# Moving, splitting and reassigning the work that a change of query block needs

### What is the reference?

```python
# N = 4096 rows, D = 512 columns, H = 8 heads of F = 64; adj is 4096 x 4096
def _L0_gnn_ref(h, adj, W, a):
    hp = jnp.einsum('nd,hdf->hnf', h, W)
    f_src = jnp.einsum('hnf,hf->hn', hp, a_src)
    f_dst = jnp.einsum('hnf,hf->hn', hp, a_dst)
    e = jax.nn.leaky_relu(f_src[:, :, None] + f_dst[:, None, :], ALPHA)
    att = jax.nn.softmax(jnp.where(adj[None] > 0, e, NEG_FILL), axis=-1)
    out = jnp.einsum('hij,hjf->hif', att, hp)
    return jax.nn.elu(jnp.transpose(out, (1, 0, 2)).reshape(N, H * F))
def _L1_gnn_ref(x1, x2, v, adj):
    # q, k, vv: x1, x2, v cut into 8 heads of 64; q times SCALE
    scores = jnp.where(adj > 0, jnp.einsum('hnd,hmd->hnm', q, k), NEG_FILL)
    out = jnp.einsum('hnm,hmd->hnd', jax.nn.softmax(scores, axis=-1), vv)
    return out.transpose(1, 0, 2).reshape(n, -1)
x = _layernorm(x + _L0_gnn_ref(x, adj, L0_gnn_W, L0_gnn_a), axis=-1)
x = _layernorm(x + _L1_gnn_ref(x, L1_gnn_x2, L1_gnn_v, adj), axis=-1)
```

### What does the change do?

Seven of the eight heads' columns are added to `x` one slot earlier, and their statistics are taken there too; only the last 64 columns are left for the change of block. VectorE takes over the rest of the two layer norms from ScalarE and GpSimd: GpSimd keeps only the power. The copy of the query into two places is one instruction instead of two. The maximum over partitions, which was an all-reduce on GpSimd, becomes a transpose on TensorE with a reduction on VectorE, for the keys and for the queries; the shift goes back over the partitions by a second transpose. The exponential reads its shift where it was made, without a copy for each head. Several steps move to other places in the order. Declarations and the bodies of functions that go are left out of the diff; those bodies stand in the listing above.

```diff
-                    def key_bound():
...
                         hold(ao_ready, a + 1)
                         nc.gpsimd.tensor_tensor(XA[:, :, at], XA[:, :, at], ao[:], ALU.add).then_inc(xa_added, 1)
-                    def rstd_step(which, n, var, chain, ready, used):
+                    def rstd_root(which, n, var, ready):
                         hold(var, n + 1)
-                        hold(used, n * SUB)
...
-                    def x_plus_g(s):
-                        hold(x_in2, s.tb * 16 + 16)
+                        nc.gpsimd.tensor_tensor(rstd[:, which], rstd[:, which], mhalf[:], ALU.pow).then_inc(ready, 1)
+                    def shift_root(s):
+                        hold(qk_chain, s.tb * 3 + 2)
+                        nc.gpsimd.tensor_tensor(qk[:], qk[:], phalf[:], ALU.pow).then_inc(qk_root, 1)
+                    def x_plus_most(s):
+                        hold(x_in2, s.gb * 16 + 16)
                         hold(g1_ready, s.T)
                         for r in range(SUB):
-                            nc.gpsimd.tensor_tensor(X1[:, r, :], X1[:, r, :], G1[:, r, :], ALU.add).then_inc(x1_sum, 1)
+                            nc.gpsimd.tensor_tensor(X1[:, r, 0 : D - F], X1[:, r, 0 : D - F], G1[:, r, 0 : D - F], ALU.add).then_inc(x1_part, 1)
+                    def x_plus_last(s):
+                        hold(g1_ready, s.T)
+                        nc.gpsimd.tensor_tensor(X1[:, :, D - F : D], X1[:, :, D - F : D], G1[:, :, D - F : D], ALU.add).then_inc(x1_sum, 1)
...
                     def q_low(s):
                         for r in range(SUB):
-                            hold(q_hi, (s.tb * SUB + r) * 2 + 2)
+                            hold(q_hi, s.tb * SUB + r + 1)
                             nc.gpsimd.tensor_tensor(
...
-                    def make_shift(s):
...
                             gat_divide(s)
                         if s.att_before:
                             att_add(s)
+                        if s.trans_tail:
+                            q_low(s)
+                            shift_root(s)
                         if s.kv:
                             kv_tile(s.T * 4)
                         if s.gat_before:
                             gat_elu(s)
                         if s.kv:
                             kv_tile(s.T * 4 + 1)
+                        if s.sums_up:
+                            x_plus_most(s)
                         if s.trans:
-                            x_plus_g(s)
-                        if s.trans_tail:
-                            q_low(s)
+                            x_plus_last(s)
+                            rstd_root(0, s.tb, x1_var, x1_rstd)
+                        if s.final and s.has_y:
+                            rstd_root(1, s.fb, y_var, y_rstd)
                         if s.turns:
                             mask_half(s.T, 1)
                         if s.kv:
                             kv_tile(s.T * 4 + 2)
-                        if s.final and s.has_y:
-                            rstd_step(1, s.fb, y_var, y_chain, y_rstd, y_ready)
-                        if s.trans:
-                            rstd_step(0, s.tb, x1_var, x1_chain, x1_rstd, x1_ready)
-                        if s.trans_tail:
-                            make_shift(s)
-                        if s.att_next:
-                            h = (s.ah + 1) % H
-                            hold(e_ready, s.A * GROUPS)
-                            nc.gpsimd.tensor_copy(shift_h[:, 1 - s.i : 2 - s.i], shift[:, h : h + 1]).then_inc(shh_ready, 1)
                         if s.turns_next:
                             mask_half(s.T + 1, 0)
                         if s.kv:
                             kv_tile(s.T * 4 + 3)
-                        if s.kv_end:
-                            key_bound()
                         if s.final and s.att:
                             if s.has_y:
                                 hold(out_done, s.fb * 16 + 16)
...
+                        if half == 1 and s.kv_end:
+                            pe.wait_ge(k_max_row, 1)
...
+                        if s.trans_tail:
+                            pe.wait_ge(shift_ready, s.tb + 1)
...
+                    def turn_key_max(s):
+                        pe.wait_ge(k_max, 1)
+                        pe.wait_ge(strip_made, s.T * 2 + 1)
+                        nc.tensor.transpose(psX, mx[:], ident[:]).then_inc(k_max_ps, 1)
+                    def turn_query_max(s):
+                        pe.wait_ge(qn_ready, s.tb + 1)
+                        pe.wait_ge(strip_made, s.T * 2 + 1 if s.turns else STRIPS)
+                        need(pe, qT_ready, s.A + 1)
+                        nc.tensor.transpose(psX, qm[:], ident[:]).then_inc(qx_ps, 1)
+                    def turn_shift(s):
+                        pe.wait_ge(spread_ready, s.tb + 1)
+                        nc.tensor.transpose(psH, spread[:], ident[0:H, 0:H]).then_inc(shift_ps, 1)
...
-                            if k == 9 and s.att_next:
+                            if k == 9 and s.kv_end:
+                                turn_key_max(s)
+                            if k == 6 and s.trans_tail:
+                                turn_query_max(s)
+                            if k == 9 and s.trans_tail:
+                                turn_shift(s)
+                            if k == (11 if s.trans_tail else 9) and s.att_next:
                                 q_step(s)
-                            if k == 12 and s.turns:
+                            if k == (14 if s.trans_tail else 12) and s.turns:
...
-                            act.wait_ge(shh_ready, s.A + 1)
+                            act.wait_ge(shift_ready, s.ab + 1)
                         act.wait_ge(s_ready, m + 1)
                         need(act, pv_done, m - 3)
-                        act.activation(E[:, g % RING, :], psS[g % 2], ACT.Exp, bias=shift_h[:, s.i : s.i + 1], scale=SCALE).then_inc(e_ready, 1)
+                        act.activation(E[:, g % RING, :], psS[g % 2], ACT.Exp, bias=shift[:, s.ab % 2, s.ah : s.ah + 1], scale=SCALE).then_inc(e_ready, 1)
...
-                    def scaled(which, rows, r, ready):
...
-                        for k in (0, 2):
-                            act.activation(qq[:, r, :, k, :], X1[:, r, :].rearrange("p (h f) -> p h f", h=H), ACT.Copy).then_inc(q_hi, 1)
+                        act.activation(
+                            qq[:, r, :, 0:3:2, :], X1[:, r, :].rearrange("p (h f) -> p h f", h=H).unsqueeze(2).to_broadcast([P, H, 2, F]), ACT.Copy
+                        ).then_inc(q_hi, 1)
...
-                            if k == 11 and s.att_next:
+                            if k == (12 if s.trans_tail else 11) and s.att_next:
                                 q_copy(s)
                             if k == 15 and s.turns:
                                 strip_copy(s, 1)
                             if k in (11, 12) and s.trans:
-                                act.wait_ge(x1_rstd, s.tb + 1)
                                 for r in (2 * k - 22, 2 * k - 21):
-                                    scaled(0, X1, r, x1_ready)
-                            if k in (13, 14) and s.trans:
-                                for r in (2 * k - 26, 2 * k - 25):
                                     square(s, s.tb, r)
-                            if k in (1, 2, 3, 4) and s.trans_tail:
-                                q_high(s, k - 1)
-                            if k in (12, 13) and s.final and s.has_y:
-                                act.wait_ge(y_rstd, s.fb + 1)
-                                for r in (2 * k - 24, 2 * k - 23):
-                                    scaled(1, XA, r, y_ready)
+                            if k in (0, 1, 2, 3) and s.trans_tail:
+                                q_high(s, k)
...
-                    def row_stats(which, rows, r, chain):
-                        nc.vector.bn_stats(stats[:, which, r, :], rows[:, r, :]).then_inc(chain, 1)
-                    def row_vars(which, n, chain, var, used):
...
+                    def row_vars(which, chain, n, var, block):
+                        dve.wait_ge(chain, n)
                         for r in range(SUB):
-                            nc.vector.bn_aggr(mv[:, which, r, :], stats[:, which, r, :]).then_inc(chain, 1)
-                        dve.wait_ge(chain, n * 2 * SUB + 2 * SUB)
-                        dve.sem_inc(var, 1)
+                            nc.vector.bn_aggr(mv[:, which, r, :], stats[:, which, r, 0 : 2 - which, :].rearrange("p c n -> p (c n)")).then_inc(chain, 1)
+                        dve.wait_ge(chain, n + SUB)
+                        nc.vector.tensor_scalar(rstd[:, which], mv[:, which, :, 1], EPS, None, ALU.add).then_inc(var, 1)
+                    def row_lead(which, chain, n, root, block):
+                        dve.wait_ge(root, block + 1)
```

(138 more changed lines are left out.)

### What does the profiler show before the change?

How to read it: one execution, slowest core, us unless ns; L and a number is a source line. 1 busy time by engine, 2 the same in 40 slices (tenths; PEclk the granted TensorE clock), 3 DMA queues, 4 the chain that set the end, 5 groups by cost and what they waited for, 6 DMA issues and landing times.

```text
span 3553.1 us, 146543 instructions
## 1 busy us (share of the span) xinstructions
PE 3201.4 (90%) x65409; PEld 2418.9 (68%) x65409; DVE 2731.3 (77%) x2910; ACT 2787.2 (78%) x3751; POOL 1516.0 (43%) x1111
## 2 busy tenths in 40 slices
PE   4956767999899989998999989998999989998998
PEld 3446655777677766776777767776677767775665
DVE  4547756888788887888788878887788878887776
ACT  3457876888888888888888888888788878886665
POOL 3468963335344353444434354334533343223110
PEclk7988988999999999999999999999999999999999
DMA  5479964445444444444444544444444433323221
GB/s 182 143 229 246 274 208 118 138 136 153 134 148 134 146 131 136 146 136 145 133 154 128 157 131 135 150 135 131 150 142 138 142 104 125 98 87 82 76 71 49
DMA packets 308693, 497.58 MB, mean 140 GB/s; under 512 B 27352, under 2 KB 166104, under 8 KB 308056
## 3 DMA queue, kind: packets, MB, share of 16 engines
q1 hardware_dynamic: 308064, 488.21, 45.4%
HBM read 419.95 MB, written 68.16 MB: 137 GB/s over the span
## 4 chain that ended last, share of the span: by engine, by line
PE 60%; ACT 13%; DVE 8%; issue 7%; POOL 4%; DMA 1%; SPq 0%; DVEq 0%; POOLq 0%; ACTq 0%
PE ps_all L1046 18%; PE ps_all L1064 16%; PE ps_all L1028 10%; PE ps_all L1030 7%; ACT steps L1108 7%; PE ps_all L1009 5%; ACT E L1119 4%; DVE plo L1249 3%; PE ps_all L1027 1%; PE ps_all L980 1%; DMA E<-in_L_gnn_x_dram 1%; DVE E L1240 1%; DVE mpos L1225 1%; DVE stats L1285 1%; POOL qq L900 1%
## 5 line engine op out<-in xcount | busy, mean ns | idle before, releaser
L1119 ACT ACTIVATE E<-ps_all,shift_h 128x1024 f32<-128x1024 f32 x1024 | 1138.9, 1112 | 443.0 <-PE ps_all L1030 368.2
L1108 ACT ACTIVATE steps<-src_bc,dst_up 128x512 fp8e4<-128x512 f32 x2048 | 1347.5, 713 | 15.2 <-DMA src_bc<-src_scratch 15.2
L1249 DVE TENSOR_TENSOR plo<-E 128x1024 f16<-128x1024 f32 x1024 | 1303.1, 1292 | 62.4 <-ACT E L1119 53.1
L1064 PE MATMUL ps_all<-vs,E 128*128 128x65 f16 x16384 | 898.3, 195 | 47.2 <-DVE plo L1249 46.8
L1064 PEld LDWEIGHTS ps_all<-vs,E 128*128 128x128 bf16 x16384 | 810.9, 97 | 93.8 <-DVE plo L1249 31.3
L1064 PE MATMUL ps_all<-vs,plo 128*128 128x65 f16 x8192 | 864.5, 192 | 0.9 <-issue 0.9
L1046 PEld LDWEIGHTS ps_all<-uw,mpos 128*128 128x128 fp8e4 x16384 | 637.3, 98 | 324.6 <-issue 97.6
L1225 DVE TENSOR_TENSOR mpos<-steps,adjT 128x512 int32<-128x512 int32 x512 | 417.7, 816 | 553.5 <-issue 338.2
L1046 PE MATMUL ps_all<-uw,mpos 128*128 128x65 f16 x16384 | 678.0, 194 | 106.7 <-DVE mpos L1225 98.4
L1064 PEld LDWEIGHTS ps_all<-vs,plo 128*128 128x128 f16 x8192 | 767.6, 100 | 1.1 <-issue 1.1
L1028 PE MATMUL ps_all<-qT,kT 128*128 128x512 f16 x2048 | 750.8, 384 | 0.0
(11 more groups left out here) (116 smaller groups left out, 2317.2 us busy)
## 6 DMA issues: line engine op xcount, KB each, us to landing
uw<-uw_scratch SPq DMA_DIRECT2D x256, 520.0 KB, 3.9
vs<-v_scratch SPq DMA_DIRECT2D x256, 260.0 KB, 3.9
kT<-kT_scratch SPq DMA_DIRECT2D x256, 256.0 KB, 3.2
adj_s<-in_adj_dram SPq DMA_DIRECT2D x112, 512.0 KB, 5.2
uw_scratch<-uws SPq DMA_DIRECT2D x16, 1040.0 KB, 5.1
src_bc<-src_scratch SPq DMA_DIRECT2D x64, 256.0 KB, 4.5
adjT_scratch<-strip SPq DMA_DIRECT2D x112, 128.0 KB, 4.1
adjT<-adjT_scratch SPq DMA_DIRECT2D x56, 256.0 KB, 4.4
```

The costliest lines, as they stand in the source:

```text
L1064: last = nc.tensor.matmul(psO[:, r, :], w, vs[:, jt, half * F1 : (half + 1) * F1], start=(jt == 0 and r == 0 and n == 0), stop=(jt == NT - ...
L1108: last = act.activation(steps[:, p % MASKS, t, :], src_bc[:, s.i, :], ACT.Relu, bias=dst_up[:, jt, s.gh : s.gh + 1], scale=STEP_UP, satura ...
L1119: act.activation(E[:, g % RING, :], psS[g % 2], ACT.Exp, bias=shift_h[:, s.i : s.i + 1], scale=SCALE).then_inc(e_ready, 1)
L1249: nc.vector.tensor_tensor(plo[:, g % RING, :], E[:, g % RING, :], Ehi[:, g % RING, :], ALU.subtract).then_inc(plo_done, 1)
```

### What were the times without the change?

| | |
|---|---|
| median of three runs | 3549.62 us |
| the profiled execution | 3554.9 us, span 3553.1 us |
| TensorE matmul (PE) busy | 3201.4 us, 90% |
| VectorE (DVE) busy | 2731.3 us, 77% |
| ScalarE (ACT) busy | 2787.2 us, 78% |
| GpSimd (POOL) busy | 1516.0 us, 43% |

### What was expected?

TensorE was taken to bound ordinary slots (45.80 of 46.00 us), with stalls at each change of block. About 30 us at the first change plus 14 at each of seven others, 128 us, gave 3424 us, between 3385 and 3470.

### Did it help?

Run time went down by 1.0%.

The changed kernel took 3512.64 us (3510.48 to 3515.28) against 3549.15 us; the ratio is 0.9898, with a 95% interval of 0.9881 to 0.9915. So it is 1.0% faster, about 36 us.

A forecast was written before the change was run, and what follows sets the result against it.

The forecast's parts named there:

- The wait for the shift and the all-reduce vanish: At a change of block: a transpose and short reductions replace GpSimd's all-reduce, 8.0 and 7.7 us; the shift wait should vanish.
- The early sum and VectorE's norm shorten the first slot after the change: First slot after a change of block: most of GpSimd's serial work leaves it; no separate size given.
- 14 us at each of seven later changes: At each change of block after the first: 14 us gained, with 7 us of the 21 left in place.
- the sum took a block as 389 us: Eight ordinary slots would make 368 us, a block takes 389, so each change of block costs about 21 us.
- 7 were to stay: At each later change of block: 7 of the 21 us stay, against VectorE's added work and in-order waits.
- 30 us at the first change: At the first change of block: about 30 us back, counting the 16.3 us shift wait and the key bound's all-reduce.
- The strongest way to be slower: VectorE waits in order and starves TensorE: Three slots at each change: some 3 us more per change, ending at 3575 us; slower by over 0.2% given 0.05.

### Why was the prediction right about the side and wrong about the size?

The main cause of the small gain: together with the shorter chain at a change of block, the change moved three steps of the order (the query's turn and the adjacency's second turn on TensorE, the copy of the turned query on ScalarE), and these made two loops between TensorE and ScalarE that took back about 62 of some 100 us. With only the copy of the turned query put behind the exponential of step 13 instead of step 12, the kernel took 3482.2 us. With the second turn of the adjacency also back at step 12 instead of 14, it took 3451.98, a ratio to the kernel before of 0.9722 (0.9706 to 0.9738), where the change as made has 0.9898 (0.9881 to 0.9915). This kernel, with both places changed, is called the mended one below. In a block VectorE and ScalarE work as long in it as in the changed kernel (332 us each).

- *The wait for the shift and the all-reduce vanish.* Right. The exponential no longer waits for its shift; before, it had waited 16.3 us at the first change and 3.6 at the third. But TensorE's standing at the end of the second slot after a change stayed (3.2 us before, 3.4 after, at the third change), now for the adjacency's loop.
- *The early sum and VectorE's norm shorten the first slot after the change.* Right: 57.65 to 49.73 us, mean of five changes. A part of it was paid a slot earlier, where the early sum lengthens the slot from 46.29 to 48.49.
- *14 us at each of seven later changes.* This is the step that failed. It counted what the change removes and what it gives VectorE, and it priced the moved places at nothing, although the diff shows them. The measured gain per block is 2.6 us (395.55 to 392.95). With the two places mended it is 12.8 (to 382.76), near the 14, and the mended kernel's 3451.98 us lie within the range that was stated. In part that is luck: the sum took a block as 389 us, so that a change of block cost 21 us, of which 7 were to stay. A block is 395.55 us and eight ordinary slots are 370, so it cost some 25, and 12 stayed.
- *30 us at the first change.* Mis-sized: 15.0 us, from 562.2 to 547.2 us for the first exponential. The shift was ready at 531.3, but the exponential stood on ScalarE behind the copy of the adjacency's turn, and that copy waited 5.04 us for the turn moved to step 14. In the mended kernel the first exponential starts at 541.8, 20.4 us earlier than before, so some 5 of the missing 15 us are the moved places here too. Where the other 10 went no run took apart; TensorE's other long waits in that slot are for VectorE's masks (8.9 us in the changed kernel).
- *The strongest way to be slower: VectorE waits in order and starves TensorE.* The wrong engine. With the scaling of the norms put back on ScalarE the kernel took 3525.88 us, ratio 0.9927 (0.9912 to 0.9942): no gain on balance, some 10 us lost, though this also loads ScalarE. In the mended kernel, with all of its new work on it, VectorE is busy for 43.93 of 49.48 us of the second slot and TensorE stands only 2.8.

How the loop works. TensorE turns the query at the end of its step 11; ScalarE copied it in its step 12; and TensorE begins step 12 with scores that go where the exponentials of steps 12 and 13 read theirs, so it needs both done. The scores of step 13 were complete at about 1313.9 us, but the exponential of them started at 1318.20, behind a copy that had stood 3.19 us for TensorE. TensorE then stood 3.34 us. Before, the copy was at step 11 behind the exponential of step 11, and the turn at step 9: two steps of TensorE's work lay between its turn and the first thing behind the copy that it needed. The copy at step 13 gives the same two steps back. The other loop ran over the end of the slot in a like way: TensorE turned the adjacency at the end of step 14, one step before it needed an exponential that stood behind the copy of that turn, and it waited 3.42 us; with the turn at step 12, three steps lie between, and the wait is gone. The Trainium skill says in "PSUM — Partial Sum Buffer", section "Engine vs sequencer instructions", that the queues of ScalarE, VectorE and GpSimd are strictly first in, first out; this trace agrees, with an exponential 4.3 us behind its ready input.

The stalls cost more than their length. After the first of them the granted clock was 0.79 on average over 8 us, between the full 2.4 GHz and the lower level, and a gather of 32 matmuls took 1.76 us in place of 0.97. In the second slot of the third change TensorE stood 9.4 us, in the mended kernel 2.8; for these 6.6 us the slot was 8.8 us longer (58.24 against 49.48).

The three moves alone, put into the kernel before, made it 28 us slower (3581.52 us, ratio 1.0082, interval 1.0067 to 1.0097). That is less than the 62 us they cost in the changed kernel, and the traces show why. The copy's loop adds 3.3 us of waiting a change in both kernels. The adjacency's loop falls where the kernel before waits 3.2 us for the shift anyway; with the moves it waits 3.4 there, and no longer for the shift.

Left open: the mended kernel still needs 382.76 us for a block where eight ordinary slots would take 370. Five slots around the change are still 1.4 to 3.4 us over an ordinary one each; no run took that apart.

### What carries over to other kernels?

When a change moves a step in an order that several engines share, price the move: count the work that lies on each engine between "I hand this over" and "I next need something behind it in the other's queue". Here two steps of TensorE's work in between and three left no wait, one left 3.42 us and none 3.34, with a lowered clock behind them; and a move by one step on one engine was enough to go from none to two. And look at what comes to stand where an old wait went: here another wait of the same length took the place of the one for the shift. A chain that becomes shorter is worth only what the next limit in its stretch leaves, so take the gain from the slot's length, not from the sum of the gaps.

### What did the runs show of the hardware beyond that?

VectorE's subtraction `plo` takes 1.20 to 1.23 us when no GpSimd instruction overlaps it. In the changed kernel 40 of them lie wholly within one GpSimd instruction on the adjacency, and there its time depends on which of the two started when. For 17 of them, which started 0.45 to 1.04 us behind GpSimd's, it was 1.98 to 2.06 us. For 22, which started within 0.01 us of GpSimd's, it was 1.22 us, and GpSimd's instruction took 3.85 us; the shortest of its kind takes 2.77. (The one left started late, and took 1.21.) One of each sort, from the timelines of GpSimd and VectorE:

```profile
1258.62 3.17 POOL L809 TENSOR_SCALAR adj_n<-adj_s 128x1024 bf16<-128x1024 int32 x1
1259.08 2.06 DVE L1247 TENSOR_TENSOR plo<-E 128x1024 f16<-128x1024 f32 x1
...
1410.29 3.85 POOL L809 TENSOR_SCALAR adj_n<-adj_s 128x1024 bf16<-128x1024 int32 x1
1410.30 1.22 DVE L1247 TENSOR_TENSOR plo<-E 128x1024 f16<-128x1024 f32 x1
```

The Trainium skill, "SBUF — State Buffer", section "SBUF: two separate sides", says that a VectorE instruction with two inputs in SBUF and a GpSimd instruction that reads SBUF exclude each other, and that the one that starts first has the port for its whole instruction. The trace agrees in that a `plo` that starts clearly behind GpSimd's instruction is the one that is slowed. Whether it is held to the end of GpSimd's can't be read: it ends 0.65 us before the end of GpSimd's span, and spans of GpSimd are rough. The early sum adds 6.3 us of GpSimd work to the last head's slot, and that slot grew by 2.2 us; in the one before the third change TensorE's waits for `plo` went from none to 1.9 us, but whether this contention is why was not tested.
